# Fourth layer's attention: values as weights on quarters of the array's columns, own heads kept and summed on VectorE

### Which function is being tuned?

```python
# L3 attention: x is (B, S, D) = (4, 512, 128), H = 16 heads of Dh = 8, causal
qkv = jnp.einsum('bsd,de->bse', x, qkv_weights).reshape(-1, 3 * D)
pre_q = qkv[:, 0 * D:1 * D].reshape(-1, S, H, Dh)
pre_k = qkv[:, 1 * D:2 * D].reshape(-1, S, H, Dh)
pre_v = qkv[:, 2 * D:3 * D].reshape(-1, S, H, Dh)
...
a = jnp.einsum('aib,ajb->aij', q, k) / scale
a = tril * a + NEG_INF * (1.0 - tril)
a = jax.nn.softmax(a, axis=-1)
heads = jnp.einsum('aij,ajb->aib', a, v)
...
# L3 ffn: 8 experts of 512 hidden, gelu, the two best of each token, weights renormalized
...
xn = _layernorm(x, axis=-1)
s = _L3_attn_ref(xn, L3_attn_qkv_weights)
g = _silu(_L3_ffn_ref(xn, L3_ffn_gate_w, L3_ffn_w1, L3_ffn_w2))
x = x + s * g
```

### Which lines change?

A second attention class takes the place of `Attention` in the fourth layer only.

- The product of probabilities and values is turned round: the values (128 keys x 32 columns of a lane) are the weights, on one quarter of the array's columns, and the turned probabilities (128 columns) are what moves. It is done once per block for its 4 lanes, behind the block's second unit, and so leaves heads x dims on partitions and (head, query) in the free dimension.
- VectorE multiplies this 128x128 with `own_heads` and sums over the heads into `oT`; two transposes at the very end put all outputs into PSUM, and the gating reads them there. The matmuls with `pick`, the copies of their results by ScalarE, and the two small products of each unit go.
- The probabilities are divided by their sums on VectorE before they are transposed (`scale`), where before the outputs were divided. So a transpose waits for `scaled`, no longer for the exponentials alone.
- Only the real rows of a last, half-filled piece of keys are transposed and multiplied, so the clearing of `p` goes; two constants are no longer loaded; `pT` has 4 buffers, not 2.

```diff
+class LaneAttention:
+
+    SCORE_BANKS, TURN_BANK, OUT_BANK, LANES, PROBS, TURNED = 4, 4, 6, 4, 3, 4
+
+    def __init__(self, g, sb, sem, blocks, queries, heads, q, k, v, mask):
+        self.g, self.nc, self.blocks, self.queries, self.heads = g, g.nc, blocks, queries, heads
+        self.units, self.q, self.k, self.v, self.mask = 2 * blocks, q, k, v, mask
+        cols = (self.keys(self.units - 1) + P - 1) // P * P
+        self.p = sb("p", [P, self.PROBS, 2, cols])
+        self.pT = sb("pT", [P, self.TURNED, 2, cols])
...
+    def keys(self, n):
+        return 2 * self.queries * (n // 2 + 1)
+
+    def pieces(self, n):
+
+        return [(c, min(P, self.keys(n) - c * P)) for c in range((self.keys(n) + P - 1) // P)]
+
...
+    def scores(self, pe, n):
+        if not self.real(n):
+            return
+        nc, nk, s = self.nc, self.keys(n), self.score_banks(n)
+        spread, later, w = self.mask
+        if n - 1 > 0:
+            pe.wait_ge(self.probs_ready, n - 1)
+        for h in range(2):
+            nc.tensor.matmul(s[:, h], self.q(n, h), self.k(n, h, 0, nk), start=True, stop=False)
+        for h in range(2):
+            ins = nc.tensor.matmul(s[:, h, nk - w:nk], spread(n, h), later(n, h), start=False, stop=True)
+        ins.then_inc(self.scores_ready, 1)
+
...
+    def exps(self, act, n):
+        if not self.real(n):
+            return
+        self.g.tables.use(ACT.Exp)
+        act.wait_ge(self.negmax_ready, n + 1)
+        nk, s = self.keys(n), self.score_banks(n)
+        for h in range(2):
+            if n - self.PROBS + 1 > 0:
+                act.wait_ge(self.turned[h], n - self.PROBS + 1)
+            ins = self.nc.scalar.activation(self.p[:, n % self.PROBS, h, 0:nk], s[:, h], ACT.Exp,
+                                            bias=self.negmax[:, n, h:h + 1], accum_out=self.rowsum[:, n, h:h + 1])
+        ins.then_inc(self.probs_ready, 1)
+
...
+    def scale(self, dve, n):
+        if self.real(n):
+            dve.wait_ge(self.rinv_ready, n + 1)
+            for h in range(2):
+                p = self.p[:, n % self.PROBS, h, 0:self.keys(n)]
+                self.nc.vector.tensor_scalar(p, p, self.rinv[:, n, h:h + 1], None, ALU.mult).then_inc(self.scaled, 1)
+
+    def turn(self, pe, n, h):
+        if not self.real(n):
+            return
+        pe.wait_ge(self.scaled, 2 * n + h + 1)
+        if n > 0:
+            pe.wait_ge(self.copied[h], n)
+        for c, rows in self.pieces(n):
+            ins = self.nc.tensor.transpose(self.g.ps[0:rows, self.TURN_BANK + h, c * P:(c + 1) * P],
+                                           self.p[:, n % self.PROBS, h, c * P:c * P + rows], self.g.ident[:])
+        ins.then_inc(self.turned[h], 1)
+
+    def copy_turned(self, eng, copy, n, h):
+        if not self.real(n):
+            return
+        eng.wait_ge(self.turned[h], n + 1)
+        if n // 2 - self.TURNED // 2 + 1 > 0:
+            eng.wait_ge(self.pv_done, n // 2 - self.TURNED // 2 + 1)
+        cols = len(self.pieces(n)) * P
+        copy(self.pT[:, n % self.TURNED, h, 0:cols], self.g.ps[:, self.TURN_BANK + h, 0:cols]).then_inc(self.copied[h], 1)
+
+    def pv(self, pe, n):
+        if not self.last(n):
+            return
+        b = n // 2
+        for h in range(2):
+            pe.wait_ge(self.copied[h], n + 1)
+        if b > 0:
+            pe.wait_ge(self.own_kept, b)
+        pieces = self.pieces(n)
+        for c, rows in pieces:
+            for lane in range(self.LANES):
+                u, h = n - 1 + lane // 2, lane % 2
+                cols = slice(lane * 32, (lane + 1) * 32)
+                ins = self.nc.tensor.matmul(self.g.ps[cols, self.OUT_BANK, 0:P], self.v(c)[0:rows, cols],
+                                            self.pT[0:rows, u % self.TURNED, h, c * P:(c + 1) * P],
+                                            start=(c == 0), stop=(c == len(pieces) - 1))
+        ins.then_inc(self.pv_done, 1)
+
+    def keep_own(self, dve, n, own_heads):
+        if not self.last(n):
+            return
+        b = n // 2
+        dve.wait_ge(self.pv_done, b + 1)
+        if b - 1 > 0:
+            dve.wait_ge(self.summed, b - 1)
+        self.nc.vector.tensor_tensor(
+            self.own[:, b % 2], self.g.ps[:, self.OUT_BANK, 0:P].rearrange("p (h q) -> p h q", h=self.heads),
+            own_heads.unsqueeze(2).broadcast_to([P, self.heads, self.queries]), ALU.mult).then_inc(self.own_kept, 1)
+
+    def sum_own(self, dve, n):
+        if not self.last(n):
+            return
+        b = n // 2
+        dve.wait_ge(self.own_kept, b + 1)
+        self.nc.vector.tensor_reduce(self.oT[:, b * self.queries:(b + 1) * self.queries],
+                                     self.own[:, b % 2].rearrange("p h q -> p q h"), AX_X, ALU.add).then_inc(self.summed, 1)
+
+    def turn_outputs(self, pe):
+        pe.wait_ge(self.summed, self.blocks)
+        pe.wait_ge(self.probs_ready, self.units)
+        for t in range(OWN // P):
+            self.nc.tensor.transpose(self.g.ps[:, t, 0:P], self.oT[:, t * P:(t + 1) * P],
+                                     self.g.ident[:]).then_inc(self.o_turned, 1)
...
-        own_cols = sb("own_cols", [P, 2, PER * W])
-        pick = sb("pick_query", [P, QB])
...
-        def block_out(n):
-
-            i = n // 2
-            return slice(i % (P // QB) * QB, (i % (P // QB) + 1) * QB), i // (P // QB)
-
-        def turn_out(n):
-            rows, _ = block_out(n)
-            return nc.tensor.matmul(g.ps[rows, Attention.OUT_BANK, P:P + 2 * QB], pick[:],
-                                    at.o[:, n % 2].rearrange("p h d -> p (h d)"), start=True, stop=True)
-
-        def collect_step(act, n):
-            rows, t = block_out(n)
-            return nc.scalar.copy(g.s[rows, t, n % 2 * 2 * QB:(n % 2 + 1) * 2 * QB], g.ps[rows, Attention.OUT_BANK, P:P + 2 * QB])
-
-        at = Attention(g, sb, sem, units=2 * BLOCKS, keys=lambda n: LATER * (n // 2 + 1), width=PER * W,
-                       q=lambda n, h: qz[lane(n, h), n // 2].rearrange("p h q -> p (h q)"),
-                       k=lambda n, h, c0, c1: kT[lane(n, h), c0:c1], v=lambda n, h, c: v[:, c, lane(n, h)],
-                       mask_before=None, mask_after=lambda n: (lambda n, h: spread[lane(n, h)], lambda n, h: later[lane(n, h)], LATER),
-                       turn_out=turn_out, collect=collect_step, own=own_cols[:])
+        at = LaneAttention(g, sb, sem, BLOCKS, QB, PER, q=lambda n, h: qz[lane(n, h), n // 2].rearrange("p h q -> p (h q)"),
+                           k=lambda n, h, c0, c1: kT[lane(n, h), c0:c1], v=lambda c: v[:, c],
+                           mask=(lambda n, h: spread[lane(n, h)], lambda n, h: later[lane(n, h)], LATER))
...
             sp.dma_start(own_heads[:], g.c["own_heads"]).then_inc(consts_loaded, 16)
-            sp.dma_start(own_cols[:], g.c["own_cols"]).then_inc(consts_loaded, 16)
-            sp.dma_start(pick[:], g.c["pick32"]).then_inc(consts_loaded, 16)
...
-            nc.gpsimd.memset(at.p[:], 0.0).then_inc(at.p_zeroed, 1)
...
             def slot(m):
                 turn(m, 1)
-                turn_out(m - 1)
                 hidden(m + 4, 1)
                 scores(m + 2)
                 outputs(m + 3)
@@ -2744,13 +2873,14 @@
 
             for m in range(-26, M + 24):
                 slot(m)
+            at.turn_outputs(pe)
...
-            dve.wait_ge(consts_loaded, 16 * 5)
+            dve.wait_ge(consts_loaded, 16 * 3)
...
             def slot(m):
                 add_up(m + 1)
-                divide(m - 2)
+                keep_own(m - 2)
                 copy_hidden(m + 3, 0)
+                sum_own(m - 2)
                 copy_turned(m - 1)
                 copy_hidden(m + 3, 1)
-                inverse_sums(m - 1)
+                inverse_sums(m)
+                scale(m)
                 maxima(m + 1)
 
             for m in range(-26, M + 24):
                 slot(m)
-            dve.wait_ge(at.collected, at.units)
             for t in range(OWN // P):
+                dve.wait_ge(at.o_turned, t + 1)
                 dve.wait_ge(mix.final, t + 1)
-                nc.vector.tensor_tensor(g.s[:, t], g.s[:, t], g.gate[:, t], ALU.mult).then_inc(gated, 1)
+                nc.vector.tensor_tensor(g.s[:, t], g.ps[:, t, 0:P], g.gate[:, t], ALU.mult).then_inc(gated, 1)
...
             def slot(m):
                 copy_second(m - 12)
-                collect(m - 13)
                 exps(m - 11)
                 gelu(m - 8)
```

More of the change, by code:

```diff
@@ L2580, in l2_stage, with real, last, score_banks @@
         l2_ffn_stage(g, mb)
+class LaneAttention:
[6 more added lines that the diff above has]
+        self.pT = sb("pT", [P, self.TURNED, 2, cols])
+        self.negmax = sb("negmax", [P, self.units, 2])
+        self.rowsum = sb("rowsum", [P, self.units, 2])
+        self.rinv = sb("rinv", [P, self.units, 2])
+        self.own = sb("own", [P, 2, heads, queries])
+        self.oT = sb("oT", [P, blocks * queries])
+        self.scores_ready = sem("scores_ready")
```

(50 more changed lines are left out.)

### Where does the old version spend its time?

How to read it: one execution, slowest core, us unless ns; L and a number is a source line. 1 busy time by engine, 2 the same in 40 slices (tenths; PEclk the granted TensorE clock), 3 DMA queues, 4 the chain that set the end, 5 groups by cost and what they waited for, 6 DMA issues and landing times. The chain is left out here.

```text
span 1093.7 us, 22615 instructions; the slowest of 8 cores (1086.0 to 1093.7 us)
## 1 busy us (share of the span) xinstructions
PE 958.7 (88%) x8091; PEld 674.5 (62%) x8091; DVE 750.2 (69%) x1568; ACT 696.8 (64%) x1944; POOL 365.2 (33%) x345
## 2 busy tenths in 40 slices
PE   4899998599997678999999999999999998757997
PEld 3556666246675246667666666676666766634776
DVE  5555553435564778888898888988889887433562
ACT  2665655248875556777777777787777876322673
POOL 3412232112342235443543454454354434210000
PEclk9999999589999779999999999999999998765996
DMA  7000000500000455434532572552454231051000
GB/s 206 27 1 1 1 1 2 165 1 2 1 1 13 131 142 122 110 52 86 143 94 49 97 141 45 119 130 50 84 135 95 63 69 31 1 173 33 1 1 5
DMA packets 36646, 71.75 MB, mean 66 GB/s; under 512 B 11168, under 2 KB 16568, under 8 KB 36536
## 3 DMA queue, kind: packets, MB, share of 16 engines
q1 hardware_dynamic: 36536, 70.31, 27.7%
HBM read 51.16 MB, written 1.05 MB: 48 GB/s over the span
## 5 line engine op out<-in xcount | busy, mean ns | idle before, releaser
L2484 ACT ACTIVATE l2f_p<-ps,l2f_negmax 128x96 f32<-128x96 f32 x384 | 125.4, 340 | 50.1 <-DVE l2f_negmax L2223 49.8
L64 ACT ACT_TABLE_LOAD x109 | 139.8, 1283 | 6.4 <-PEq L37 3.9
L1910 PE MATMUL ps<-l2f_wqkv,l2f_xsT 128*128 128x512 f32 x288 | 142.5, 618 | 1.1 <-ACT l2f_xsT L2431 0.8
L280 POOL TENSOR_TENSOR l_p<-l_p,l_rinv 128x256 f32<-128x256 f32 (+18 forms) x64 | 74.8, 1168 | 199.1 <-DVE l_rinv L274 199.1
L1752 POOL TENSOR_TENSOR l2f_cosd<-l2f_cosd,l2f_rn 128x1024 f32<-128x1024 f32 x48 | 91.3, 1901 | 137.6 <-DVE l2f_cosd L2216 137.6
L1796 POOL TENSOR_TENSOR l2f_p<-l2f_p,l2f_rinv 128x384 f32<-128x384 f32 x96 | 82.4, 858 | 66.9 <-DVE l2f_rinv L2231 66.9
L267 ACT ACTIVATE l_p<-ps,l_negmax 128x128 f32<-128x128 f32 (+27 forms) x160 | 79.5, 503 | 13.8 <-DVE l_negmax L251 12.4
L1947 PE MATMUL ps<-l2f_kT,l2f_qT 64*64 64x96 f32 x1536 | 86.9, 254 | 0.0
L251 DVE TENSOR_REDUCE l_negmax<-ps 128x2 f32<-128x256 f32 (+22 forms) x80 | 61.3, 766 | 32.8 <-PE ps L237 23.4
L1947 PEld LDWEIGHTS ps<-l2f_kT,l2f_qT 64*64 64x64 f32 x1536 | 68.3, 136 | 24.3 <-issue 24.3
L2484 ACT ACTIVATION_READ_ACCUMULATOR l2f_p<-ps,l2f_negmax 128x1 f32 x384 | 78.5, 205 | 0.0
(11 more groups left out here) (271 smaller groups left out, 2127.4 us busy)
## 6 DMA issues: line engine op xcount, KB each, us to landing
mamba_rows<-mamba_low_rank SPq DMA_DIRECT2D x64, 256.0 KB, 8.0
l2f_wqkv<-L_ffn_Wqkv_dram SPq DMA_DIRECT2D x18, 512.0 KB, 8.4
l2f_vw<-l2f_vt SPq DMA_DIRECT2D x24, 384.0 KB, 4.2
l_w<-L_w_dram SPq DMA_DIRECT2D x10, 768.0 KB, 12.6
l2f_vw<-l2f_vt SPq DMA_DIRECT2D x24, 256.0 KB, 3.6
l2f_wo<-L_ffn_Wo_dram SPq DMA_DIRECT2D x6, 512.0 KB
l2f_vw<-l2f_vt SPq DMA_DIRECT2D x18, 128.0 KB, 2.3
l2f_w<-L_ffn_W_dram SPq DMA_DIRECT2D x6, 344.0 KB
```

What stands on the lines that cost most here:

```text
L64: self.nc.scalar.preload_act_table_set(name)
L280: self.nc.gpsimd.tensor_tensor(self.p[:, n % self.bufs, :, 0:nk], self.p[:, n % self.bufs, :, 0:nk], self.rinv[:, n].unsqueeze(2).broadcas ...
L1910: ins = nc.tensor.matmul(g.ps[:, 2 * (k % 2) + hf], xsT[:, WINDOW + t * P:WINDOW + (t + 1) * P], wqkv[:, d % SLOTS, k * HD + hf * 512:k * ...
L2484: ins = nc.scalar.activation(p[:, i % 2, c], g.ps[:, 4, c * KW:(c + 1) * KW], ACT.Exp, bias=negmax[:, s, col:col + 1], accum_out=rowsum[:, ...
```

### How long did it take before?

| | us |
|---|---|
| device time, median of 3 runs | 1090.85 |
| device time, fastest run | 1090.4 |
| span of the profiled execution (slowest core; no other time of that execution is recorded) | 1093.7 |
| spans of its 8 cores | 1086.0 to 1093.7 |
| PE busy | 958.7 (88%) |
| DVE busy | 750.2 (69%) |
| ACT busy | 696.8 (64%) |
| POOL busy | 365.2 (33%) |

### Faster or slower?

Run time stayed within half a per cent, down by 0.49%.

| | ratio to the kernel before | 95% interval |
|---|---|---|
| changed kernel, 11 runs beside 11 of before | 0.9951 | 0.9936 to 0.9967 |

What follows compares the result with a forecast made beforehand. The prediction took PE to bound the fourth layer from about 1013 to 1074 us, then a chain of single steps at the lower clock. Sum: 1090.85 - 6 (end) - 2 (loop, from 0 to 3) = 1083 us, range 1075 to 1092.

Steps and rivals of the forecast that it cites:

- The loop is bound by PE: Fourth layer, about 1013 to 1074 us: PE busy for all of 19 us in one stretch at full clock.
- The new product saves 5 to 9 us of PE, at 45 to 70 ns an instruction: Fourth layer's value product: 45 to 70 ns an instruction in place of about 117, 5 to 9 us less over the stage.
- 0 to 3 us of it remain in the loop: Fourth layer's loop: the longer chain through ScalarE and VectorE eats the PE saving, 0 to 3 us remain.
- 1 to 1.5 us for a pair of slots: Loop: 1 to 1.5 us more on the chain through ScalarE and VectorE for each pair of slots.
- The end gains 6 us: Last 20 us, single steps at the lower clock: -4 -1.3 +1 and some shorter waits, about -6 us.
- The last block's product: End: the last block's 32 instructions take some 3 us in place of twice 3.59.
- The early table load: End: no copy of outputs keeps ScalarE, so the Silu table (1.28 us) is loaded early, counted as -1.3 us.
- ScalarE's own work or the clock alone holds the loop: Follow-up rival for the loop: PE's waits only show slack, reordering VectorE changes the loop within 1 us; no chance given.

### Why was the prediction wrong?

The prediction was 1083 us, a gain of 7.9 us; measured was a ratio of 0.9951 (0.9936 to 0.9967), 5.3 us (3.6 to 7.0). Below, the loop is the stretch from the fourth layer's first scores to its last, and the end is what follows; loops are compared at the same mean granted clock.

- **"The loop is bound by PE": right.** PE was busy 67.69 of 70.80 us in it.
- **"The new product saves 5 to 9 us of PE, at 45 to 70 ns an instruction": right, at its better edge, and more work went than it counted.** The 160 instructions take 7.2 us in all, 45 ns each, where they took 23.4 us before. PE's work in the loop fell by 10.3 us at an equal clock: the matmuls with `pick` went too, which the estimate left out, and part of the product moved behind the loop, as it is now done once per block. The 70 ns it leant on, for a product of the first layer on half the columns, was read from a window that cut the first of three groups; whole, the 24 instructions took 1.93 us, 80 ns each.
- **"0 to 3 us of it remain in the loop": this is the step that failed.** Nothing remained; the loop became 1.2 us longer at an equal clock (72.0 after 70.8 us, and 75.9 after 74.7). The chain was named rightly: exponentials, inverse, division, maxima, the adding of an expert's outputs (it frees the PSUM bank), the next hidden chunk. Its price was right too, as far as PE's waits measure it: 1 to 1.5 us for a pair of slots were foreseen, and the waits grew by 11.5 us in the loop (from 3.1 to 14.6 us, clock 0.96), 1.4 us for each of 8 pairs. What failed is the sum: 8 pairs at 1 to 1.5 us are 8 to 12 us, which leaves nothing of 5 to 9 us. In the slots with an expert's outputs the length is now that of the chain through ScalarE and VectorE, and what PE saves there does not enter; in the slots with the value product it does. With that product's instructions on the same quarter one after another, 5.3 us slower over the loop, the loop was 76.8 us in place of 72.0.
- **"The end gains 6 us": nearly right, 7 us (22.1 to 15.2 us), but much of it is work that ran at the lower clock.** The last block's product took 1.63 us on core 1, where two of 3.59 us each stood; the forecast had put 3 us. In a run of the kernel before with only the order of VectorE changed, the clock stayed up longer on two cores and their end was 17.0 us in place of 22.1. So against an end whose clock stays up the change gains some 2 us, and about 5 us lie in matmuls that ran at 1.2 GHz before. The new end depends less on the clock: on the core where it was lowest (0.66, and 0.77 to 0.78 on the other three) it took 16.1 us in place of 14.9 or 15.0. Whether the change itself also keeps the clock up longer is open. The early table load (1.3 us foreseen), with the activation behind it, was worth 2 us in the trace.

**The main cause of the small gain** is the division of the probabilities ahead of the transposes, which sits on the chain that now sets the loop. With it left out, the time fell to 0.9875 (0.9849 to 0.9900) of the kernel before, so the division takes back some 8 us (5 to 12 by the intervals) of the 14 that the rest of the change gives. In the trace the loop fell from 75.9 to 71.9 us, 2.8 us below the 74.7 us of the kernel before at that clock, and the end by about 1 us. In part it hurts by what queues behind it on VectorE: with the division kept and only the adding of the experts' outputs moved ahead of the maxima, the loop fell from 75.9 to 72.2 us and the ratio to 0.989 (0.9852 to 0.9929). The same move in the kernel before left the loop as it was (ratio 0.9983, 0.9964 to 1.0001), since PE waited 0.9 us for the adding there and 8.9 us in the changed kernel. With both edits the loop was 69.9 us. So the division costs 4.0 us of loop with the adding behind the maxima and 2.3 us with it ahead. Even then the loop is only 4.8 us below the 74.7 us of the kernel before, where PE's work is 10.5 us less (61.55 after 72.06), and PE still waits 8.4 us; what bounds it there was not tried.

That ScalarE's own work or the clock alone holds the loop is ruled out: at the same ScalarE work (43.9 us) and the same mean clock (0.89) the loop was 75.9, 72.2, 71.9 and 69.9 us, as VectorE's order and work were changed. ScalarE's steps are on the chain all the same (table loads 24.7% of it between 1038 and 1064 us, exponentials 15.8%), and no run shortened them.

### What carries over to other kernels?

Where the bounding engine is relieved, don't subtract a new wait from its saving as one sum: go slot by slot, compute in each the longest chain through the other engines with the new step in it, and take the longer of that and the bounding engine's work; and multiply a cost for each pair of slots by the number of pairs. After such a change look again at the order on the engine that was idle before. What frees the bounding engine's buffer (here the adding) goes ahead of what is only needed a slot later (here the maxima). Slack in one slot doesn't pay for work in another: the same product in another order, 5.3 us slower over the loop, cost 4.8 us of it although PE waited 14 us there.

### What did the runs show of the hardware?

Matmuls with 32-column weights of 128 rows, 128 moving columns in fp32, at full clock: 24 that went to another quarter of the array after every second instruction took 0.86 us, 36 ns each; in runs of six on the same quarter, 1.59 us, 66 ns each. Runs of four cost next to nothing (16 in 0.66 after 0.64 us). At a mean clock of about 0.6, in runs of eight, it was 126 ns against 51. Where in each run the last two instructions had weights of 64 rows, 32 took 4.49 us at full clock, 140 ns each, against 1.22 us with all the 64-row weights at the end, one change of shape in place of seven. The Trainium skill, page "TensorEngine Tiling (Array Packing)", section "Tiling Modes", states that different tiles can load weights and multiply in parallel, and its section "Theoretical Speedup" gives up to 4 times for 32 columns; the traces agree that they overlap, with a factor of 1.8 at full clock and 2.5 at the lower one between the two orders. The order of the instructions decides it, by no more than two exchanged loops.

The clock fell from 2.4 to 1.2 GHz 2 to 3 us after the last scores on all cores of the kernel before, on core 1 in the midst of a group of transposes, with PE busy in every one of these microseconds. It fell 5 to 8.5 us after them on cores 0 to 3 of the changed kernel (read in windows of 1 us); on three of these PE had stood idle for over 2 us before, and the clock had stayed up through that. Between cores of one run of the kernel before, with the order of VectorE changed, a fall 11 us after the last scores went with an end of 17.0 us, and one 2 to 3 us after them with 22.3 us, for the same 76 matmuls.

The division of an SBUF tile in place took 484 ns for 512 columns and 317 ns for 192, so 0.52 ns a column; the maxima from PSUM took 1218 ns for 1024 and 684 ns for 512, so 1.04 ns a column. The Trainium skill, page "VectorE: DVE Perf Modes", section "Mode 2×_2P — use both read ports for one tensor", states that fp32 tensor_scalar between SBUF tiles runs at twice the rate and PSUM operands can't; the two slopes agree, though the maxima are also another operation, so these rows don't show that PSUM is the reason.
